# Adding scatter into the output, gathers two tiles ahead, and extra matmuls in TensorE's waits, in a perceiver block with experts

**Profile.** The page is one execution under the profiler, slowest core; times in us unless marked ns, Lnnn a source line. Parts: engine busy times, 40 slices in busy tenths (PEclk is TensorE's granted clock), DMA queues, the critical chain, the costliest instruction groups (busy, mean ns, idle before and its releaser), DMA issues.

```text
span 1173.9 us, 18092 instructions
## 1 busy us (share of the span) xinstructions
PE 1067.7 (91%) x5462; PEld 905.2 (77%) x5463; DVE 904.1 (77%) x1714; ACT 590.8 (50%) x1092; POOL 172.7 (15%) x181
## 2 busy tenths in 40 slices
PE   4999999999999999999968788856999999999991
PEld 3788888888888888888857688745888888888880
DVE  5599899898989989898977989956367665665644
ACT  3577666677766667766643222232245543443420
POOL 4511001111101111100103322301011110110110
PEclk9999999999999999999988888967999999999996
DMA  5210111110111111011012200236056554354106
GB/s 224 90 37 10 46 45 45 45 45 5 40 45 45 45 45 40 5 45 45 1 73 81 72 1 0 94 122 242 19 211 226 190 205 170 136 212 172 36 26 225
DMA packets 19443, 101.39 MB, mean 86 GB/s; under 512 B 3344, under 2 KB 3344, under 8 KB 12240
## 3 DMA queue, kind: packets, MB, share of 16 engines
q1 hardware_dynamic: 16288, 90.74, 21.4%
q0 software_dynamic: 3120, 10.23, 2.6%
HBM read 91.78 MB, written 9.18 MB: 86 GB/s over the span
## 4 chain that ended last, share of the span: by engine, by line
PE 74%; DVE 14%; issue 4%; ACT 4%; DMA 2%; POOL 0%; DVEq 0%; ACTq 0%; SPq 0%; POOLq 0%
PE proj L1286 10%; PE proj L1288 10%; PE proj L1287 10%; PE turn L1398 3%; PE gate L1286 3%; PE gate L1287 3%; PE gate L1288 3%; PE up L1288 3%; PE up L1286 3%; PE up L1287 3%; PE y_ps L1286 3%; PE y_ps L1288 3%; PE y_ps L1287 3%; PE mix L1342 3%; PE score L1388 2%
## 5 line engine op out<-in xcount | busy, mean ns | idle before, releaser
L812 DVE TENSOR_TENSOR w_lo<-w_raw,w_hi 128x2048 fp32r<-128x2048 f32 x48 | 108.4, 2289 | 44.2 <-ACT w_hi L746 38.9
L653 ACT ACTIVATE keys<-proj 64x512 fp32r<-64x512 f32 x128 | 76.0, 594 | 103.4 <-PE proj L1288 101.7
L422 POOL TENSOR_TENSOR qbd_lo<-qT,qbd_hi 32x256 fp32r<-32x256 f32 x64 | 48.8, 762 | 479.5 <-PE score L1389 458.6
L746 ACT ACTIVATE w_hi<-w_raw 128x2048 fp32r<-128x2048 f32 x48 | 90.0, 1909 | 48.2 <-PE y_ps L1288 29.3
L781 ACT ACTIVATE gate_tanh<-gate 128x512 f32<-128x512 f32 x38 | 22.8, 601 | 168.0 <-PE up L1288 168.0
L1286 PE MATMUL proj<-ctx_hi,wk_hi 128*128 128x512 f32 x256 | 101.6, 397 | 1.8 <-issue 0.8
L1286 PE MATMUL proj<-wv_hi,ctx_hi 128*128 128x512 f32 x256 | 102.7, 401 | 0.0
L1287 PE MATMUL proj<-wv_lo,ctx_hi 128*128 128x512 f32 x256 | 100.2, 391 | 0.0
L1288 PE MATMUL proj<-wv_hi,ctx_lo 128*128 128x512 f32 x256 | 100.1, 391 | 0.0
L912 DVE CUSTOM_DVE_ANT_0 soft<-score,mask_add 128x512 f32<-128x512 f32 x128 | 85.9, 688 | 18.3 <-issue 13.9
L1287 PE MATMUL proj<-ctx_lo,wk_hi 128*128 128x512 f32 x256 | 100.0, 391 | 0.0
(11 more groups left out here) (251 smaller groups left out, 2750.4 us busy)
## 6 DMA issues: line engine op xcount, KB each, us to landing
w_raw<-in_gate_up SPq DMA_DIRECT2D x16, 2048.0 KB, 7.8
ctx_raw<-in_ctxT SPq DMA_DIRECT2D x16, 1024.0 KB, 4.8
w_raw<-in_down SPq DMA_DIRECT2D x16, 1024.0 KB, 4.8
mask_raw<-in_mask SPq DMA_DIRECT2D x32, 128.0 KB, 2.5
w_raw<-results SPq DMA_DIRECT2D x8, 512.0 KB, 8.4
resid<-in_x SPq DMA_DIRECT2D x2, 1024.0 KB, 7.8
l_raw<-in_wk SPq DMA_DIRECT2D x2, 1024.0 KB, 6.0
normed_rows<-xn SPq DMA_DIRECT2D x8, 256.0 KB, 6.5
```

Of the source, the lines that this page charges most:

```text
L653: nc.scalar.activation(keys[own, j, half, :], proj[u % 2][own, :], ACT.Copy).then_inc(kv_hi, 1)
L746: nc.scalar.activation(hi, raw, ACT.Copy).then_inc(piece_hi[n], 1)
L812: return nc.vector.tensor_tensor(out_lo, whole, hi.bitcast(F32), ALU.subtract)
```

**Old kernel.**

| what | value |
|---|---|
| median of three runs | 1174.48 us |
| profiled execution's own time | 1175.64 us |
| its span in the trace | 1173.9 us |
| busy share PE, DVE, ACT, POOL | 91%, 77%, 50%, 15% |
| last matmul of the last tile begins | 1148.97 us |
| plain scatters of a tile, issue to landing, median | 2.8 us |
| TensorE pieces on the chain of waits, 758.9 to 764.3 | 1.97 + 3.43 us |
| the same two groups again, 775.7 to 781.1 | 1.97 + 3.43 us |
| routing's last group of matmuls (16), from 791.77 | 3.62 us |
| first gather, from 796.78 | 5.45 us |

**Task.**

```python
x = x + xattn(layernorm(x), ctx, ctx, mask, ...)   # 16 heads, batch 16, 64 queries, 512 keys, width 512
x = x + attn(layernorm(x), ...)                    # cumulative sums over the 64 positions, four 512x512 weights
x = x + ffn(layernorm(x), ...)                     # 8 experts, 2 per token

def ffn(x):                                        # D = 512, F = 1024
    probs = softmax(x @ router)
    weights, indices = top_k(probs, 2)
    shares = softmax(weights)                      # two shares per token
    full = sum(one_hot(indices, 8) * shares[..., None], axis=2)
    hidden = silu(x @ gating_E) * (x @ up_E)       # for each expert E
    return einsum("BTED,BTE->BTD", hidden @ down_E, full)
```

**Change tried.**

- The residual goes to `out` early, tile by tile. The shares are stored by GpSimd to HBM (`share_rows`), gathered per slot, and multiplied in as a tile's result leaves PSUM. The scatter adds into `out`, each after the one before has landed; slots without a token get an index beyond the bounds. Loading back, blends and last stores are gone.
- Tile t+2 is gathered when tile t has been turned, instead of tile t+1.
- At the front ScalarE copies query product 4 out and splits the first context before it spreads the first batch's queries.
- `keep_warm` runs matmuls of the identity with itself into a PSUM bank that is free at that point; nothing reads them.

The diff, without the declarations:

```diff
...
-        token_of, result_of = sb("token_of", [P, SLOT_TILES + 1], U32), sb("result_of", [P, SLOT_TILES + 1], U32)
+        token_of, share_of, added_to = (sb(n, [P, SLOT_TILES + 1], U32) for n in ("token_of", "share_of", "added_to"))
+        token_f, result_f, unused = (sb(n, [P, SLOT_TILES + 1], F32) for n in ("token_f", "result_f", "unused"))
+        slot_share = [sb(f"slot_share{n}", [P, 1], F32) for n in range(2)]
         share = sb("share", [P, TOP, NT], F32)
...
+            def residual_row(i):
+                sp.wait_ge(l2_done, i + 1)
+                sp.dma_start(out[P * i:P * i + P, :], resid[:, i, :]).then_inc(rows_kept, 16)
+
             sp.wait_ge(l2_lo, 3)
...
                 normed_row(i)
+                residual_row(i)
             sp.wait_ge(o_lo_done, 2 * STEPS)
...
                 normed_row(i)
+            for i in range(NT - 2, NT):
+                residual_row(i)
             with sp.Fori(1, EXPERTS) as e:
...
                     piece(e, n)
-
-
-            sp.wait_ge(all_results, 1)
-            for n in range(2):
-                sp.wait_ge(piece_lo[n], EXPERTS * PIECE_PARTS[n])
-            for i in range(NT):
-                first = 1 + TOP * P * i
-                sp.dma_start(back[i], results[first:first + TOP * P, :].rearrange("(p k) d -> p k d", k=TOP)
-                             ).then_inc(back_in[i], 16)
-            for i in range(NT):
-                sp.wait_ge(blended, TOP * i + TOP)
-                sp.dma_start(out[P * i:P * i + P, :], resid[:, i, :]).then_inc(stored, 16)
-            sp.wait_ge(stored, 16 * NT)
...
             for table, pattern, base, step in ((row_token, [[0, TOP], [P, NT]], 0, 1),
-                                               (row_result, [[1, TOP], [TOP * P, NT]], 1, TOP)):
+                                               (row_result, [[NT, TOP], [1, NT]], 1, TOP * NT)):
                 nc.gpsimd.iota(table[:, :, :], pattern=pattern, base=base, channel_multiplier=step,
...
+            def share_slots(t, par):
+                if t >= 2:
+                    pool.wait_ge(y_out, t - 1)
+                nc.gpsimd.indirect_dma_start(
+                    out=slot_share[par][:, :], out_offset=None, in_=share_rows[:, :],
+                    in_offset=bass.IndirectOffsetOnAxis(ap=share_of[:, t:t + 1], axis=0)).then_inc(share_in[par], 16)
+
             def result(t, par):
                 pool.wait_ge(y_out, t + 1)
+                if t >= 1:
+                    pool.wait_ge(y_stored, 16 * t)
                 nc.gpsimd.indirect_dma_start(
-                    out=results[:, :], out_offset=bass.IndirectOffsetOnAxis(ap=result_of[:, t:t + 1], axis=0),
-                    in_=y_sb[par][:, :], in_offset=None).then_inc(y_stored, 16)
+                    out=out[:, :], out_offset=bass.IndirectOffsetOnAxis(ap=added_to[:, t:t + 1], axis=0),
+                    in_=y_sb[par][:, :], in_offset=None, bounds_check=TOK - 1, oob_is_err=False,
+                    compute_op=ALU.add).then_inc(y_stored, 16)
...
             tokens(0, 0)
+            pool.wait_ge(share_made, 1)
+            nc.gpsimd.dma_start(share_rows.rearrange("(p n) a -> p (n a)", p=P), share[:, :, :].rearrange("p k i -> p (k i)")
+                                ).then_inc(share_kept, 16)
+            tokens(1, 1)
             def tile(t):
-                if t >= 1:
-                    pool.wait_ge(xgt_mm, t)
-                tokens(t + 1, 1 - t % 2)
+                if t + 2 <= SLOT_TILES:
+                    pool.wait_ge(xgt_mm, t + 1)
+                    tokens(t + 2, t % 2)
+                if t == 0:
+                    pool.wait_ge(places_made, 1)
+                    pool.wait_ge(share_kept, 16)
+                    pool.wait_ge(rows_kept, 16 * NT)
+                share_slots(t, t % 2)
                 if t >= 1:
...
                 result(t, t % 2)
+                last = min(t + 2, SLOT_TILES)
+                pool.wait_ge(xg_in[last % 2], 16 * (last // 2) + 16)
                 pool.wait_ge(y_stored, 16 * t + 16)
-                nc.gpsimd.memset(minus_half[:, 0:1], 0.0).then_inc(all_results, 1)
...
-            def queries(b, par):
-                for h in range(4):
+            def queries(b, par, heads=range(4)):
+                for h in heads:
                     rows = slice(32 * h, 32 * h + 32)
...
             weight(3, wf_in, wf_hi, wf_raw)
-            act.wait_ge(zeros_made, 5)
-            act.wait_ge(q_out, 4)
-            queries(0, 0)
             query_out(4)
...
                 context(0, half)
-            for n in range(5, 8):
-                query_out(n)
+            query_out(5)
+            act.wait_ge(zeros_made, 5)
+            act.wait_ge(q_out, 4)
+            queries(0, 0, range(2))
+            query_out(6)
+            queries(0, 0, range(2, 4))
+            query_out(7)
...
             link(nc.vector.tensor_copy(token_of[:, :], swap[0][:, 0:SLOT_TILES + 1]))
-            nc.vector.tensor_copy(result_of[:, :], swap[0][:, SLOT_TILES + 1:2 * SLOT_TILES + 2]).then_inc(routed, 1)
+            link(nc.vector.tensor_copy(token_f[:, :], swap[0][:, 0:SLOT_TILES + 1]))
+            nc.vector.tensor_copy(result_f[:, :], swap[0][:, SLOT_TILES + 1:2 * SLOT_TILES + 2]).then_inc(routed, 1)
...
             link(nc.vector.reciprocal(share[:, 0, :], share[:, 0, :]))
-            link(nc.vector.tensor_tensor(share[:, 1, :], share[:, 1, :], share[:, 0, :], ALU.mult))
+            nc.vector.tensor_tensor(share[:, 1, :], share[:, 1, :], share[:, 0, :], ALU.mult).then_inc(share_made, 1)
+            dve.wait_ge(routed, 1)
+            link(nc.vector.tensor_scalar(unused[:, :], result_f[:, :], 0.0, float(TOP * TOK), ALU.is_equal, ALU.mult))
+            link(nc.vector.tensor_scalar(share_of[:, :], result_f[:, :], -1.0, 0.0, ALU.add, ALU.max))
+            nc.vector.tensor_tensor(added_to[:, :], unused[:, :], token_f[:, :], ALU.add).then_inc(places_made, 1)
...
                     dve.wait_ge(y_stored, t * 16)
-                nc.vector.tensor_copy(y_sb[par][:, :], y_ps[:, :]).then_inc(y_out, 1)
+                dve.wait_ge(share_in[par], (t + 2 - par) * 8)
+                nc.vector.tensor_scalar(y_sb[par][:, :], y_ps[:, :], slot_share[par][:, :], None, ALU.mult).then_inc(y_out, 1)
...
             expert_tiles(dve, tile, tail)
-            for i in range(NT):
-                dve.wait_ge(back_in[i], 16)
-                for k in range(TOP):
-                    if TOP * i + k:
-                        dve.wait_ge(blended, TOP * i + k)
-                    nc.vector.scalar_tensor_tensor(resid[:, i, :], back[i][:, k, :], share[:, k, i:i + 1], resid[:, i, :],
-                                                   ALU.mult, ALU.add).then_inc(blended, 1)
...
                 return pe.matmul(out_, l_lo, r_hi, start=False, stop=last)
+
+            def keep_warm(bank, count):
+
+                for _ in range(count):
+                    pe.matmul(bank[:, 0:P], ident[:, :], ident[:, :], start=True, stop=True)
...
             mixing(B - 1, False, 3)
+            pe.wait_ge(a_out, 8 * B - 2)
+            keep_warm(mix[0], 3)
+            pe.wait_ge(a_out, 8 * B)
+            keep_warm(mix[0], 4)
+            pe.wait_ge(at_hi, NT)
+            keep_warm(mix[0], 4)
             output(NT - 1)
...
                 n = g * 2 + u
+                if u == 0:
+                    if not at_start(g):
+                        pe.wait_ge(l2_act, g * 6 - 3)
+                    pe.wait_ge(t2_hi, g * 4 + 2)
+                    keep_warm(keys2[0], 4)
+                    pe.wait_ge(t2_hi, g * 4 + 4)
+                    keep_warm(keys2[0], 3)
                 pe.wait_ge(t2_lo, g * 2 + 2)
...
                                                   (keys2[u], wk2_hi, wk2_lo))):
+                    if at_start(g) and u == 0:
+                        pe.wait_ge(l2_hi, k + 1)
+                        keep_warm(ps, 5 if k else 2)
                     if at_start(g):
...
                 pe.wait_ge(wp_split, 1)
+                if not at_start(g):
+                    pe.wait_ge(lg_out, g * 2)
+                for link in (7, 8, 9, 10, 11):
+                    pe.wait_ge(links, (g * 2 + 1) * LINKS + link)
+                    keep_warm(swap[0], 3 if link < 11 else 4)
                 pe.wait_ge(o_lo_done, g * 2 + 2)
...
             def normed_turned(g):
+                pe.wait_ge(l2_done, g * 2 + 2)
+                keep_warm(swap[0], 3)
+                pe.wait_ge(bn3, g * 2 + 2)
+                keep_warm(swap[0], 4)
+                pe.wait_ge(rstd3_done, g + 1)
+                keep_warm(swap[0], 3)
                 for t in range(2):
...
             for u in range(2):
+                if u:
+                    for link in (9, 10, 11):
+                        pe.wait_ge(links, (2 * STEPS - 1) * LINKS + link)
+                        keep_warm(keys1[0], 3)
                 pe.wait_ge(o_lo_done, 2 * STEPS - 1 + u)
...
+            pe.wait_ge(lg_out, NT)
+            keep_warm(keys1[0], 4)
```

(22 more changed lines are left out.)

**Outcome.** The kernel now needs 1.8% less time.

The changed kernel takes 1153.70 us (median of four runs, 1150.62 to 1156.38) where the kernel before takes 1174.66. The ratio is 0.982, 95% interval 0.981 to 0.984: 1.8% faster. The profiled execution took 1154.40 us; its span is 1152.6 us. The four runs lie 5.8 us apart, the four of before 1.2 us; nine further runs of the kernel before lie 5.3 us apart (1170.09 to 1175.41, median 1174.21).

A forecast was written before the change was run, and what follows sets the result against it. Bounds where the change acts: the front, the chain from last attention batch through routing to first expert tile, and the write-back. Sum: 1174.5 - 18 - 2.5 - 9.5 - 1 + 0.5 = 1144 us, range 1135 to 1154.

The forecast's parts named there:

- The write-back: Behind the last expert tile: loading rows back, sixteen blends and stores drop out, so the end comes near 1156, minus 18 us.
- the estimated 4 to 5: Last scatter at the end: adding in place also reads the target, so 4 to 5 us against the plain scatter's 2.8.
- ends when landed: At the end: the kernel ends when the scatter that adds in place has landed, near 1156 us.
- The front: Start of the kernel: moving seven query copies of 0.41 us behind product 4's copy-out frees about 3 us, 2.5 counted.
- The clock: TensorE's holes: added matmuls raise the low clock; 13 us if all ran at full clock, 9.5 counted.
- the second attention's steps: Second attention: its steps are bound by VectorE, so the change gives 1 us at most there.
- the cost that the prediction set at 0.5: The added copy ahead of routing's end and the residual stores cost some 0.5 us.
- The feared case: Expert tiles: adding scatters outlasting a tile's 18 us, say 21 each, give about 1200 us; chance of slower 0.03.

**Why the kernel is 21 us faster, and why not 30.**

**The write-back is the largest part, and it was mis-sized.** The prediction said that the kernel ends when the adding scatter has landed, 18 us sooner. The landing was right: 7.0 us after the last product starts (1139.08 to 1146.11), where the kernel before needed 25.10 us to its end, 18.1 us less. The last scatter takes 4.8 us from issue to landing, inside the estimated 4 to 5, against 2.8 for the plain one. The step that failed is "ends when landed". GpSimd then runs over eight branches (1.3 us) and a closing drain of 4.98 us, which nothing covers any more. The last product to the end takes 13.54 us, so the write-back gives 11.6 us and not 18. That the drain is the cause was shown: with drains put into earlier waits the closing one fell to 0.21 us and the same way to 8.83 us; with 30 more small DMAs issued by GpSimd it rose to 7.43 us and 16.04 us.

**The front was right.** 2.5 us were forecast for moving query copies behind the copy-out on which TensorE waits; the first key product starts 2.1 us sooner (50.07 to 47.95). The prediction counted seven copies; the trace has eight, in 39.23 to 42.73. No run took this step back alone; in the four traces of the new order the gain is 1.9 to 2.7 us.

**The clock is the second part, right in kind and too large in size.** The prediction counted 9.5 us for matmuls at the low clock outside the second attention's steps and 1 inside. With the extra matmuls left out and the rest kept, the kernel took 1160.55 us in place of 1153.70, so they are worth 6.9 us by the medians; between the two traces the last product starts 5.4 us later. In the second attention, up to the normed rows of its third step, they gave 0.1 us. Two things took the difference. First, the added work itself stands in the way in routing: TensorE ran 5.46 us of it from 775.54, VectorE's links were done at 779.7, and VectorE then waited 2.00 us for the counting matmuls in place of 1.00. Ahead of the first expert product it ran 5.91 us from 790.14, and the gathered rows, landed at 794.71, waited until 795.89. From the last router product to the first expert product the changed kernel took 22.97 us and the one without extra matmuls 22.99: in this execution they gained nothing there. Second, the clock still fell in places. The granted clock of the changed kernel around 756:

```profile
746.00:751.00 5.00, 5.00 (x44) 5.00 (x44) 4.90 (x8) 1.62 (x5) 2.73 (x3) 1.00 0.02 3
751.00:756.40 5.40, 4.20 (x36) 3.73 (x35) 5.26 (x6) 1.43 (x4) 3.38 (x3) 1.00 0.97 337
756.40:763.20 6.80, 6.53 (x19) 5.28 (x19) 5.25 (x7) 2.22 (x3) 0.05 (x1) 0.50 1.00 368
```

and in the kernel with drains put into GpSimd's earlier waits, which runs the same instructions there:

```profile
746.00:751.00 5.00, 5.00 (x45) 5.00 (x44) 4.90 (x8) 1.68 (x4) 3.19 (x3) 1.00 0.15 33
751.00:756.00 5.00, 3.81 (x33) 3.35 (x31) 4.86 (x6) 1.26 (x3) 2.97 (x3) 1.00 0.92 334
756.00:763.00 7.00, 6.28 (x37) 5.35 (x38) 5.18 (x7) 2.48 (x3) 0.00 (x0) 1.00 0.97 366
```

TensorE had been busy to much the same share (4.20 of 5.40 us, 3.81 of 5.00); in one execution the clock fell to 1.2 GHz for 6.8 us, in the other it stayed at 2.4. The second one's first expert product starts 4.5 us sooner. The changed kernel's runs differ in the same way: its mean granted clock was 0.992 in the fastest run (1150.62 us), 0.986 and 0.987 in the next two (1152.99 and 1154.40) and 0.979 in the slowest (1156.38), and without the extra matmuls 0.956 in all four runs, which lie 1.7 us apart. But such a spread does not need these matmuls. The kernel before took 1170.09 to 1173.17 us in four of nine runs, at 0.953 to 0.955, and 1174.21 to 1175.41 in the other five, at 0.949.

The Trainium skill, "TensorE: Matmul & The Clock Gate", Part 1 (the HAM clock gate), says that the ratio of the clock gate takes two values only, half and full, and that the number of matmuls at the low clock before it rises differs from run to run of one kernel. The traces agree on the two values, as every low stretch is at 0.50; what differs here are later falls, of which the changed kernel has four between 596 and 1137 us and the one with the earlier drains one.

**A gain that was not in the sum.** From the first key product to the last product of the last tile the changed kernel's trace is 7.6 us shorter than that of before, and only part of that is the clock. Without the extra matmuls the second attention, up to the normed rows of its third step, was still 0.9 us shorter than before, the way from there to the first expert product 0.7 and the expert tiles 0.5. On the second of these ways the first gather landed 3.67 us after its issue in place of 5.45; why is open, and for the other two no cause was shown. Of the cost that the prediction set at 0.5, the added copy took 0.25 us on the chain (VectorE's first copy of the routing result to the gather's issue, 1.30 us before and 1.55 after).

**What did not matter.** Gathers two tiles ahead: with the extra matmuls left out, the expert tiles take 343.3 us against 343.9 before, so these gathers and all else that the change does there are worth 0.5 us together. The feared case, adding scatters slower than a tile, did not come near: the median is 4.9 us and the longest 7.0, against tiles of about 18.

**The sum.** By the traces 11.6 (write-back) + 2.1 (front) + 5.4 (extra matmuls) + 2.2 (the rest) = 21.3 us, the difference of the spans (1173.9 and 1152.6). Of the forecast of 30, 6.5 were lost behind the landing and about 5 to the clock, and 2.2 that no term had forecast came back. So the measured 1153.70 us lies inside the forecast of 1135 to 1154 by 0.3 us, with two of the four runs (1154.40 and 1156.38) beyond it; that it lies inside is in part luck.

**What to carry to other kernels.**

When the last stage is taken away, ask what then ends the kernel: an engine's closing work that the stage had covered becomes the end. If GpSimd issues many DMAs, its closing drain can be taken over by drains in waits that it has anyway, if these waits are longer (here 11 to 14 us for drains of 6.7 to 8.2). Matmuls added to hold the clock pay where TensorE waits ahead of a stretch of real products; here that was the last batch's output and the first expert products, 2.2 us each. Put fewer of them than the wait holds at the low clock, because where they outlast it the real work stands behind them, and expect the gain to differ from run to run.

**What the runs showed of the hardware.**

- GpSimd's closing drain, when all its DMAs had landed, takes about 82 ns for each DMA that it issued since its last drain (39, 60 and 90 DMAs: 3.26, 4.98 and 7.43 us; 2 DMAs: 0.21 us), and the count covers DMAs that landed hundreds of microseconds ago.
- A drain right behind gathers also lasts until they have landed: with three DMAs since the drain before, two such drains ended 0.17 and 0.16 us after the landing.
- A scatter that adds costs GpSimd 1.63 us in the median, against 0.99 for the plain one, and lands 4.9 us after its issue, against 2.8; between 4.3 and 7.0 in the changed kernel's trace, against 2.7 to 3.7.
- The clock can fall in one execution and hold in another after the same instructions at much the same busy share (4.20 of 5.40 us and 3.81 of 5.00): 0.50 for 6.8 us in one, 1.00 and then 0.97 in the other.
